# Twelve pieces in place of six for the transform of a node tile in a graph network kernel

### Which function is being tuned?

```python
def _rgcn_layer(x, W, self_w, b, src, dst, edge_type, num_nodes):
    xW = jnp.einsum('ni,rio->rno', x, W)
    msg = xW[edge_type, src]
    agg = jax.ops.segment_sum(msg, dst, num_segments=num_nodes)
    return agg + x @ self_w + b
h = _rgcn_layer(x, W1, self_w1, b1, src, dst, edge_type, N_NODES)
h = jax.nn.relu(h)
out = _rgcn_layer(h, W2, self_w2, b2, src, dst, edge_type, N_NODES)
x = _layernorm(x + out)
```

### Which lines change?

The loop calls a piece at every tile of a ring in place of every second one, and the parts are cut anew. Piece k does the parts from `CUTS[k]` to `CUTS[k + 1]`; piece 0 turns the own rows, and the last one adds own rows and bias. The first parts now come in the piece after tile 1 (before: tile 2), and the last piece comes after tile 11 (before: tile 10).

```diff
-    PIECES = 6
+    PIECES = 12
...
-    assert COLS <= P and RING // 2 == PIECES and RINGS * RING == COLD and KEPT * NC == OVL
+    assert COLS <= P and RING == PIECES and RINGS * RING == COLD and KEPT * NC == OVL
...
-            CUTS = [0, 0, 4, 8, 12, 15, 16]
+            CUTS = [0, 0, 2, 4, 6, 8, 10, 12, 13, 14, 15, 16, 16]
...
-                        if j % RING % 2 == 0:
-                            k = (j % RING) // 2
-                            done = BODY * c + (i - j % RING)
-                            with pe.If(pe.snap(last, min_val=0, max_val=TILES) <= done):
-                                piece(layer, k)
-                                if k == PIECES - 1:
-                                    pe.reg_add(node, node, 1)
-                                    pe.reg_load(last, scalars_row[0:1, bass.ds(pe.snap(node, min_val=0, max_val=NT - 1), 1)])
+                        k = j % RING
+                        done = BODY * c + (i - j % RING)
+                        with pe.If(pe.snap(last, min_val=0, max_val=TILES) <= done):
+                            piece(layer, k)
+                            if k == PIECES - 1:
+                                pe.reg_add(node, node, 1)
+                                pe.reg_load(last, scalars_row[0:1, bass.ds(pe.snap(node, min_val=0, max_val=NT - 1), 1)])
```

### What does the profiler show before the change?

How to read it: one execution, slowest core, us unless ns; L and a number is a source line. 1 busy time by engine, 2 the same in 40 slices (tenths; PEclk the granted TensorE clock), 3 DMA queues, 4 the chain that set the end, 5 groups by cost and what they waited for, 6 DMA issues and landing times.

```text
span 1344.1 us, 27497 instructions
## 1 busy us (share of the span) xinstructions
PE 1183.9 (88%) x6968; PEld 1020.3 (76%) x6969; DVE 745.0 (55%) x2437; ACT 498.1 (37%) x434; POOL 966.8 (72%) x1030
## 2 busy tenths in 40 slices
PE   3899899998898989898969988889998899888998
PEld 2677687888787878787758888878787777777876
DVE  5777666776554544444625555554556555555553
ACT  5999987864343423231220000212322211131314
POOL 6777777777777767675637777777777777777774
PEclk9999999998898989898977899959999888888989
DMA  7733535445443334343357555334443433343434
GB/s 267 247 106 106 165 107 166 148 122 168 118 121 116 117 96 120 97 121 92 113 193 227 164 165 172 107 106 118 124 121 113 115 113 113 113 121 113 119 112 126
DMA packets 74205, 180.26 MB, mean 134 GB/s; under 512 B 17455, under 2 KB 39565, under 8 KB 72836
## 3 DMA queue, kind: packets, MB, share of 16 engines
q0 software_dynamic: 48384, 132.19, 33.2%
q1 hardware_dynamic: 25732, 47.07, 10.4%
HBM read 160.75 MB, written 14.95 MB: 131 GB/s over the span
## 4 chain that ended last, share of the span: by engine, by line
PE 67%; issue 6%; DVE 4%; ACT 4%; DVEq 3%; DMA 2%; ACTq 1%; POOL 0%; POOLq 0%
PE bank L527 27%; PE bank L516 22%; PE bank L555 9%; ACT packed L645 3%; PE bank L489 3%; PE bank L540 2%; DMA rows<-hidden,src_now 2%; PE bank L493 2%; DVEq L919 2%; DVE sums L884 2%; DVE onehot L880 1%; PE bank L620 1%; PE bank L496 1%; ACTq L640 1%; PE bank L483 0%
## 5 line engine op out<-in xcount | busy, mean ns | idle before, releaser
L527 PE MATMUL bank<-onehot,rows 128*128 128x96 f32 x4032 | 626.4, 292 | 99.7 <-DVE onehot L880 55.5
L527 PEld LDWEIGHTS bank<-onehot,rows 128*128 128x128 f32 x4032 | 586.5, 206 | 164.1 <-DVE onehot L880 92.8
L398 POOL DMA_INDIRECT rows<-in_x_dram,src_now x504 | 477.3, 947 | 185.7 <-issue 106.3
L884 DVE TENSOR_TENSOR sums<-sums,bank 128x192 f32 x1028 | 363.0, 353 | 440.0 <-PE bank L527 425.7
L398 POOL DMA_INDIRECT rows<-hidden,src_now x504 | 476.6, 946 | 176.0 <-issue 97.5
L880 DVE TENSOR_SCALAR onehot<-bank,key_now 128x96 f32<-128x96 f32 x1012 | 319.7, 316 | 123.5 <-issue 41.5
L516 PE MATMUL bank<-weights,packed 128*125 128x256 f32 x1216 | 319.6, 403 | 18.2 <-ACT packed L645 18.1
L516 PEld LDWEIGHTS bank<-weights,packed 128*125 128x125 f32 x1216 | 226.8, 199 | 50.6 <-ACT packed L645 21.9
L704 ACT ACTIVATE sums<-sums,hot_step 128x1921 bf16<-128x1921 int16 x121 | 218.8, 1904 | 16.6 <-DVE hot_step L867 8.9
L555 PE MATMUL bank<-sums 128*128 128x192 f32 (+1 forms) x800 | 190.8, 348 | 10.2 <-DVE sums L884 8.2
L645 ACT ACTIVATE packed<-sums 128x1000 f32 (+1 forms) x76 | 148.9, 2007 | 127.4 <-DVE sums L884 87.6
(11 more groups left out here) (77 smaller groups left out, 259.6 us busy)
## 6 DMA issues: line engine op xcount, KB each, us to landing
pair_dram<-sums SPq DMA_DIRECT2D x5, 1920.0 KB, 7.4
sums<-pair_dram SPq DMA_DIRECT2D x5, 1920.0 KB, 8.2
rows<-in_x_dram,src_now POOLq DMA_INDIRECT x504
rows<-hidden,src_now POOLq DMA_INDIRECT x504
weights<-in_L_gnn_W_dram SPq DMA_DIRECT2D x16, 256.0 KB
sums<-sums SPq DMA_DIRECT2D x4, 850.0 KB, 7.1
own<-in_x_dram SPq DMA_DIRECT2D x20, 125.0 KB
hidden<-result SPq DMA_DIRECT2D x20, 125.0 KB
```

Of the source, the lines that this page charges most:

```text
L398: return pool.indirect_dma_start(out=rows[:, buf, :], out_offset=None, in_=table, in_offset=bass.IndirectOffsetOnAxis(ap=index, axis=0))
L527: mm = pe.matmul(to[:, h, :], rows[:, buf, h * P:(h + 1) * P], onehot[:, oh, :], start=True, stop=True)
L884: return dve.tensor_tensor(part, part, to, ALU.add)
```

### How long did it take before?

| what | value |
|---|---|
| median time of 3 runs | 1347.88 us (1347.08 to 1348.89) |
| the profiled execution's own time | 1346.2 us |
| its span | 1344.1 us |
| TensorE busy (PE) | 1183.9 us, 88% |
| GpSimd busy (POOL) | 966.8 us, 72% |
| VectorE busy (DVE) | 745.0 us, 55% |
| ScalarE busy (ACT) | 498.1 us, 37% |
| mean granted TensorE clock | 0.922 |

### Did it help?

New time over old: 1.0275, so slower.

The changed kernel takes 1385.43 us (median of 4 runs, 1383.72 to 1387.44) against 1348.39 us before in the same comparison: 1.0275 times the time, 95% interval 1.0253 to 1.0296. It is slower by 37 us. The number of matmuls is the same (6968), and the mean granted clock of TensorE went from 0.922 to 0.892.

A forecast was written before the change was run, and what follows sets the result against it. The prediction took the first layer's loop to be bound by TensorE and ScalarE, the second by the gather. 10.3 us lost against 16.5 gained gave about 6 us less, minus one for bubbles: 1343 us, range 1338 to 1354.

The forecast's parts named there:

- two tiles of 0.43 us move out of the stretch: First layer's loop: two tiles leave the 3.44 us between transforms, each ring about 0.86 us longer, 10.3 us lost.
- the pause of VectorE at the turn of its loop hides: Every fourth first-layer ring: tile 2's 5.17 us wait overlaps the transform's end; ring 21.56 to 16.9 us, four give 16.5.
- the broken-up idle keeps the clock up: Rings where VectorE's loop turns: assumed shorter idles keep TensorE at full speed, citing a 2 us pack wait.
- The fall of the clock: Alternative outcome: if just TensorE's clock falls as today, the kernel takes about 1350 us.
- the longer rings vanish in the second layer: Second layer: gather runs at its own pace, waits for TensorE at most 0.4 us; twelve buffers absorb longer rings.
- the added tests and branches cost about one us: Added branches in the loop: hidden behind queued products, with one us taken off the gain for bubbles.

### Why was the prediction wrong?

1343 us was forecast, in a range of 1338 to 1354, and the kernel takes 1385.43. The main cause is TensorE's clock. A ring is 12 gathered tiles, and in nearly every ring of the first layer's loop one node tile is transformed between them. With the change the transform's last piece comes one tile later and its first products one tile earlier, so that TensorE has too little to do until ScalarE has packed the next sums: it stands idle for 2.1 to 2.3 us in each such ring, the granted clock then falls to half speed (0.57 over the 3.86 us behind one such wait), and rings with an idle wait of 0.7 to 1.0 us that took 15.6 to 15.8 us before take 18.1 to 19.5. With four surplus products (eight matmul instructions) in that wait and nothing else changed, the granted clock in those rings is 1.00, and the kernel takes 1348.16 us instead of 1385.43. Sixteen rings of the first layer's loop took 272.45 us before, take 300.35 with the change and 265.19 with the wait filled.

Point by point:

- That two tiles of 0.43 us move out of the stretch that ScalarE needs for its pack, and that a ring gets 0.86 us longer by it, 10.3 us over twelve rings: right in size. With the wait filled, the twelve rings without a turn of VectorE's loop are 10.6 us longer than before. TensorE's wait itself grew by more, 1.32 us (0.96 to 2.28, later 0.78 to 2.10); 0.20 of this had been idle time already, ahead of one of the two tiles. The forecast named no length for the new wait.
- That the pause of VectorE at the turn of its loop hides, for 16.5 us in four rings: right. Before the change the rings with the turn took 20.8 to 21.6 us; with the wait filled they take 16.5 to 16.7 (forecast: 16.9), 17.8 us less in the four. So the sixteen rings would have been 7.3 us faster, where the forecast saw 6. Outside of them 3.7 us are lost again, 2.8 of these ahead of the first ring, for which no cause was looked for; the second layer starts 3.5 us earlier.
- That the broken-up idle keeps the clock up: this step failed. It rested on a wait of 2 us for the pack, in the trace before, that was said to have left the products behind it at full speed. There was no such wait. What lasted 2 us at that place is ScalarE's pack, in the chain that ended last; TensorE had other work beside it, and its wait for the pack was 0.78 us, as its timeline shows (the first row is of the chain, the second of the timeline):

```profile
662.05 2.02 ACT packed L645
```

```profile
664.11 1.99 PE L516 MATMUL bank<-weights,packed 128*125 128x256 f32 x8 [0.78 <-ACT packed L645]
```

  The longest of TensorE's 22 waits for a pack in that trace was 1.0 us, so it held no case of what the change would bring. In the changed kernel all 17 waits of 2.1 to 2.3 us in the first layer are followed by slow products: the first four matmul instructions take 1.82 to 2.07 us, in place of 1.13 with the wait filled. Nor would one real wait have settled it, as the same length does both: with six pieces, but the first products and the last piece where the change puts them, one wait of 2.28 us left eight matmul instructions at 1.99 us and the next made them 3.78 us. The fall of the clock had been priced, but only for the four rings with the loop's turn (1350 us), not for every ring with the longer wait. In the first layer it cost 35.9 us, by the start of the second layer in the changed kernel (723.41 us) and in the one with the wait filled (687.49 us); 35.2 of it lie in the sixteen rings.
- That the longer rings vanish in the second layer, where GpSimd's gather sets the pace and has twelve buffers: too simple. From its first gather to the end the second layer takes 661.7 us in place of 653.1. With the wait filled it is 658.6 us, so 5.5 us come from the longer rings and 3.1 us from the clock. GpSimd's waits for TensorE in the stretch with transforms in every ring show it, first before (885 to 1060 us) and then after (925 to 1075 us), as total us, times, longest:

```profile
POOL rows L398 <- PE bank L527: 12.6, 41, 0.4
```

```profile
POOL rows L398 <- PE bank L527: 16.1, 28, 3.3
```

  Before, no wait is above the 0.3 to 0.4 us that stands ahead of every gather; after, the gather stops for up to 3.3 us until a buffer comes free. By that mean of 0.31 a wait, 28 of them make 8.6 us, and the other 7.5 us are real stops.
- That the added tests and branches cost about one us: they cost nothing that shows. With the fine pieces, but the first products and the last piece behind the tiles where they were before the change, the kernel takes 1348.5 us, 0.9998 times before.

So the loss adds up as -3.5 us (longer rings and the hidden turn in the first layer), +35.9 (clock there), +5.5 (longer rings in the second layer), +3.1 (clock there), which is the 41.0 us between the spans. The last two are a split by one profile of each kernel, with four surplus products whose own cost isn't separated, and executions of the kernel before alone lie between 1346.92 and 1351.38 us; their sizes are rough.

The Trainium skill, in "TensorE: Matmul & The Clock Gate", section "HAM oscillation — how this bites in real kernels", tells of a matmul kernel whose waits for data let the clock fall each time, so that every next block starts slow. This case's trace agrees in kind: in one ring the granted clock is 0.98 in the stretch with the wait, 0.57 behind it and 1.00 later, and over sixteen rings its mean is 0.86, against 1.00 with the wait filled.

### What carries over to other kernels?

When work is cut finer and spread, look first at where its first and last pieces come to lie: the distance from the last piece of one unit to the first of the next is what hides another engine's answer, and here the finer cut as such changed nothing while that distance cost 37 us. When a change lengthens a wait of TensorE in a loop (here 1.84 us in place of 0.96 already brought half-speed products), price these too, in every round. Read how long TensorE was idle from its own timeline: the duration of the work that it waits for, in the chain that ended last, says something else (here 2.02 us against 0.78). And don't take one wait that the clock survived as a licence. Idle TensorE time that can't be avoided may be worth filling with surplus products, as long as they end before the awaited data come (here they won back what the change had lost, and no more).

### What did the runs show of the hardware that was not expected?

The clock's answer to a wait depends on more than its length. In the changed kernel's second layer two rings with a wait of 2.17 us stand side by side (windows, columns as above), the first with products at half speed behind it and the second without:

```profile
993.00:1011.51 18.51, 16.34 (x93) 14.21 (x92) 8.29 (x26) 5.33 (x8) 9.45 (x10) 0.91 0.29 86
1011.51:1028.46 16.95, 14.78 (x93) 12.97 (x92) 8.20 (x26) 5.33 (x8) 12.98 (x14) 1.00 0.43 120
```

The wait and the order of the work are the same, the mean clock is 0.91 in one and 1.00 in the other, and the rings differ by 1.56 us. What decides it was not tested. The granted clock has two levels, 1.2 and 2.4 GHz, says the Trainium skill in "TensorE: Matmul & The Clock Gate", section "Part 1: The HAM clock gate (the "warmup" mystery)". The durations agree, with four matmul instructions of the same kind at 1.05 or at 2.07 us. So a row of 0.57 or 0.91 is a mean over a stretch with both.

VectorE's pause at the turn of its loop took up to 4.9 us before the change and 3.0 us at the turn near 497 us in the changed kernel, though nothing on VectorE was changed. TensorE did not wait for it there; why it got shorter was not tested.
